# A Mamba-2 scan stage: y in four separate quarters, out projection in two passes, per-chunk arrays stored by chunk

## The edit

The order of TensorE's work in a scan chunk becomes one list, SORD, which also numbers the banks of the Z, S and Y products. The out projection, one pass of 16 steps with two 512-column matmuls each (O), becomes a pass A over the first 512 output columns with the sum of squares, and a pass B over the other 512. The norm's scale is made while B runs; each half is added to the residual by itself. Y0 to Y3, adjacent but for E steps before, stand apart, with out-projection steps between them. The buffer that takes silu(z) and is turned into y exists three times instead of twice, so its load waits for the chunk two before. The third buffer lies where the second feed-forward weight slot is, so the load of that slot moves from chunk 4 to the end of the scan. Last, the three arrays in memory are laid out by chunk: stores of the first stage now write pieces of 256 B, and loads of the scan read 4096 B a partition. The waits of the feed-forward stage on the last chunk count two increments for each chunk.

```diff
 WI = {}
 
 
+SORD = ("Z0 Z1 Z2 A0 A1 A2 E0 A3 A4 Z3 A5 S0 A6 E1 A7 S1 A8 A9 S2 Y0 A10 A11 E2 S3 A12 A13 A14 "
+        "A15 Y1 B0 B1 E3 B2 B3 B4 E4 Y2 B5 B6 B7 E5 B8 B9 B10 Y3 B11 B12 E6 B13 B14 E7 B15").split()
+
+
 def _mk_wi():
     n = 0
     for i in range(NCH):
-        for kind in ("Z", "S", "Y"):
-            if kind == "S" and i == NCH - 1:
-                continue
-            for q in range(4):
-                WI[(kind, i, q)] = n
+        for w in SORD:
+            if w[0] in "ZY" or (w[0] == "S" and i < NCH - 1):
+                WI[(w[0], i, int(w[1:]))] = n
                 n += 1
     return n
...
     fconst_h, smask_h = din("fconst", [128, 8]), din("smask", [128, 1])
     nwcol_h = din("nwcol", [128, NDC])
     out = nc.dram_tensor("out", [T, DM], F32, kind="ExternalOutput").ap()
-    sz_dram = dint("sz_dram", [16, 128, T], BF16)
-    xd_dram = dint("xd_dram", [16, 128, T], BF16)
-    x1_dram = dint("x1_dram", [16, 128, T], BF16)
+    sz_dram = dint("sz_dram", [NCH, 128, DIN], BF16)
+    xd_dram = dint("xd_dram", [NCH, 128, DIN], BF16)
+    x1_dram = dint("x1_dram", [NCH, 128, DIN], BF16)
     lam_dram = dint("lam_dram", [NCH, 96 * 128], BF16)
     xf_dram = dint("xf_dram", [128, NDC * T], BF16)
     h1_dram = dint("h1_dram", [T, DM])
...
     Gm = cv("Gm", OFF["Bp"], [128, T], BF16)
     eg = [cv(f"eg{q}", OFF["R_A"] + q * 8192, [128, 4096], BF16) for q in range(2)]
     x1 = [cv(f"x1_{q}", OFF["R_A"] + 16384 + q * 4096, [128, DIN], BF16) for q in range(2)]
-    yt = [cv(f"yt{q}", OFF["R_A"] + 24576 + q * 4096, [128, DIN], BF16) for q in range(2)]
+    yt = [cv(f"yt{q}", OFF["R_A"] + 24576 + q * 4096 if q < 2 else OFF["R_C"] + 16384,
+             [128, DIN], BF16) for q in range(3)]
     wout = cv("wout", OFF["R_B"], [128, 16 * DM], BF16)
     Zs = cv("Zs", OFF["R_D"] + 32768, [128, DIN], BF16)
     xh = [cv(f"xh{q}", OFF["R_F"] + q * 4096, [128, DM], F32) for q in range(2)]
...
     s_em, s_er, s_ee, s_eg = sem("s_em"), sem("s_er"), sem("s_ee"), sem("s_eg")
     s_wm, s_we, s_om, s_oe = sem("s_wm"), sem("s_we"), sem("s_om"), sem("s_oe")
     s_hb, s_hs, s_xw, s_xn = sem("s_hb"), sem("s_hs"), sem("s_xw"), sem("s_xn")
-    s_x1, s_sz, s_xh = [[sem(f"{n}{q}") for q in range(2)] for n in ("s_x1", "s_sz", "s_xh")]
+    s_x1, s_xh = [[sem(f"{n}{q}") for q in range(2)] for n in ("s_x1", "s_xh")]
+    s_sz = [sem(f"s_sz{q}") for q in range(3)]
     s_h1 = [sem("s_h10"), sem("s_h11")]
     s_dg, s_rr = sem("s_dg"), sem("s_rr")
...
                                         [[NDC * T, 128], [T, NDC], [1, 128]]),
                                 xfst[j % 2][:, :]).then_inc(s_xf[j % 2], 16)
 
+            def cmaj(d, f, c0, n):
+                return bass.AP(d.tensor, c0 * 128 * DIN + f * 128,
+                               [[DIN, 128], [128 * DIN, n], [1, 128]])
+
             def x1_stores(k):
                 xi = XL.index(k)
                 for hf in range(2):
                     e.wait_ge(s_te, 2 * TL.index(k) + hf + 1)
                     sl = (2 * xi + hf) % 4
-                    e.dma_start(x1_dram[k - 19][:, hf * 1024:(hf + 1) * 1024],
+                    e.dma_start(cmaj(x1_dram, k - 19, 8 * hf, 8),
                                 xst[sl][:, :]).then_inc(s_xs[sl], 16)
 
             def xd_store(j):
                 e.wait_ge(s_xd, j + 1)
-                e.dma_start(xd_dram[j], xdb[j % 2][:, :]).then_inc(s_xds[j % 2], 16)
+                e.dma_start(cmaj(xd_dram, j, 0, 16), xdb[j % 2][:, :]).then_inc(s_xds[j % 2], 16)
 
             for s in range(RAMP, NST):
                 for k in PE_AFTER.get(s - 1, []):
...
                 if STEPS[s][0] == "z":
                     j = int(STEPS[s][1:])
                     e.wait_ge(s_ev, UORD[(s, 3)] + 1)
-                    e.dma_start(sz_dram[j], zt[j % 3][:, :]).then_inc(s_zo[j % 3], 16)
+                    e.dma_start(cmaj(sz_dram, j, 0, 16), zt[j % 3][:, :]).then_inc(s_zo[j % 3], 16)
                 if STEPS[s] == "c28":
                     e.wait_ge(s_dv, DV["la"])
                     for g in range(4):
...
                 xd_store(k - 19)
 
             def ld_x1(i):
-                e.dma_start(x1[i % 2][:, :], bass.AP(x1_dram.tensor, i * 128,
-                                                     [[T, 128], [128 * T, 16], [1, 128]])
+                e.dma_start(x1[i % 2][:, :], x1_dram[i]
                             ).then_inc(s_x1[i % 2], 16)
 
             def ld_sz(i):
-                e.dma_start(yt[i % 2][:, :], bass.AP(sz_dram.tensor, i * 128,
-                                                     [[T, 128], [128 * T, 16], [1, 128]])
-                            ).then_inc(s_sz[i % 2], 16)
+                e.dma_start(yt[i % 3][:, :], sz_dram[i]
+                            ).then_inc(s_sz[i % 3], 16)
 
             def ld_xd(i):
-                e.dma_start(xdc[i % 2][:, :], bass.AP(xd_dram.tensor, i * 128,
-                                                      [[T, 128], [128 * T, 16], [1, 128]])
+                e.dma_start(xdc[i % 2][:, :], xd_dram[i]
                             ).then_inc(s_xc[i % 2], 16)
 
             def ld_xh(i):
...
                                     [[4096, 3], [1, 2048]])).then_inc(s_rb[hf], 16)
 
             def st_h1(i):
-                e.wait_ge(s_oe, i + 1)
+                e.wait_ge(s_oe, 2 * i + 2)
                 e.dma_start(h1_dram[ts(i), :], xh[i % 2][:, :]).then_inc(s_h1[i % 2], 16)
 
             for q in range(4):
...
                     ld_rb(i + 2, 0)
                 if i >= 1:
                     if i + 1 < NCH:
-                        e.wait_ge(s_om, i)
+                        if i >= 2:
+                            e.wait_ge(s_om, 2 * (i - 1))
                         ld_sz(i + 1)
                         e.wait_ge(s_yd, 2 * i)
                         ld_xd(i + 1)
...
                                             bass.AP(src.tensor, j * 128,
                                                     [[INTER2, 128], [128 * INTER2, NDC],
                                                      [1, 128]])).then_inc(f_w0[j], 16)
-                    if i == 4:
+                    if i == NCH - 1:
+                        e.wait_ge(s_om, 2 * (NCH - 1))
                         ffn_group(e, 0, 1, 1, w_g2, w_u2, INTER2)
             ffn_pool(e)
...
                 e.matmul(bank(n % 2), LA[0:99, ts(i)], RB[0:99, ts(q, 512)],
                          start=True, stop=True).then_inc(s_em, 1)
 
-            def op(i, f):
+            def oa(i, f):
                 if f == 0 and i:
-                    e.wait_ge(s_oe, i)
+                    e.wait_ge(s_oe, 2 * i - 1)
                 if f % 8 == 0:
                     e.wait_ge(s_yd, 2 * i + f // 8 + 1)
                 if i == 0:
                     e.wait_ge(s_wos, f + 1)
-                y = yt[i % 2][:, ts(f)]
+                y = yt[i % 3][:, ts(f)]
                 e.matmul(bank(4)[:, 0:128], y, y, start=(f == 0), stop=(f == 15))
-                for q in range(2):
-                    mm = e.matmul(bank(2 + q), y, wout[:, f * DM + q * 512:f * DM + (q + 1) * 512],
-                                  start=(f == 0), stop=(f == 15))
+                mm = e.matmul(bank(2), y, wout[:, f * DM:f * DM + 512],
+                              start=(f == 0), stop=(f == 15))
                 if f == 15:
                     mm.then_inc(s_om, 1)
 
-            order = "Z0 Z1 Z2 O0 O1 E0 O2 O3 Z3 S0 E1 S1 O4 O5 S2 E2 O6 O7 S3 O8 E3 O9 O10 O11 " \
-                    "E4 O12 O13 O14 E5 O15 Y0 E6 Y1 E7 Y2 Y3".split()
+            def ob(i, f):
+                if f == 0 and i:
+                    e.wait_ge(s_oe, 2 * i)
+                mm = e.matmul(bank(3), yt[i % 3][:, ts(f)],
+                              wout[:, f * DM + 512:(f + 1) * DM],
+                              start=(f == 0), stop=(f == 15))
+                if f == 15:
+                    mm.then_inc(s_om, 1)
+
             e.wait_ge(s_te, 2 * len(TL))
             e.wait_ge(s_me, len(MISC))
             for q in range(8):
                 ex(0, q)
             for i in range(NCH + 1):
-                for w in order:
+                for w in SORD:
                     a, q = w[0], int(w[1:])
-                    if a == "O" and i >= 1:
-                        op(i - 1, q)
+                    if a == "A" and i >= 1:
+                        oa(i - 1, q)
+                    if a == "B" and i >= 1:
+                        ob(i - 1, q)
                     if a == "E" and i + 1 < NCH:
                         ex(i + 1, q)
                     if a == "Z" and i < NCH:
...
                     if q == 3 and i < NCH - 1:
                         e.wait_ge(s_we, WI[("S", i, 3)] + 1)
                         e.activation(Hbf[:, :], Hst[:, :], AF.Copy).then_inc(s_hb, 1)
-                    if q == 5 and i >= 1:
+                    if q == 4 and i >= 1:
                         e.wait_ge(s_dg, 2 * i)
                         e.activation(rs[:, 1:2], rs[:, 0:1], AF.Ln, bias=EPS_RMS,
```

(46 more changed lines are left out.)

## The program it belongs to

```python
xn = layernorm(x)
def mamba2_mixer(u):                        # u = rmsnorm(xn) * norm_w
    z, xBC, dt = split(u @ in_proj_w.T)     # 2048, 2304, 32 columns
    x, B, C = split(silu(causal_conv4(xBC) + conv_b))
    dt = softplus(dt + dt_bias); dA = exp(dt * -exp(A_log))
    # for each step t:  h = h * dA_t + dt_t * B_t * x_t ;  y_t = h . C_t
    y = scan(...) + D * x
    y = rmsnorm(y * silu(z), ssm_norm_w)    # norm over 2048
    return y @ out_proj_w.T                 # 2048 -> 1024
h = xn + mamba2_mixer(...)
attn = h + ffn1(rmsnorm(h))                 # 1024 -> 2752 -> 1024, gated
out = x + attn + ffn2(xn)                   # 1024 -> 3072 -> 1024, int weights
```

## Baseline

| what | value |
|---|---|
| median of 3 runs | 1993.2 us (1991.89 to 1999.54) |
| profiled execution, its own time | 2006.04 us |
| its span, slowest core | 2004.4 us (cores 1983.6 to 2004.4) |
| TensorE busy | 1783.6 us, 89% of the span |
| VectorE, ScalarE, GpSimd busy | 965.7, 672.5, 387.7 us |
| packets of memory traffic | 208415, of which 135072 under 512 B |
| scan stage, first to last out-projection matmul | 667.7 to 1009.6 us |
| granted TensorE clock, mean of the slowest core | 0.924 |

### One profiled run, no edit

How to read it: one execution, slowest core, us unless ns; L and a number is a source line. 1 busy time by engine, 2 the same in 40 slices (tenths; PEclk the granted TensorE clock), 3 DMA queues, 4 the chain that set the end, 5 groups by cost and what they waited for, 6 DMA issues and landing times.

```text
span 2004.4 us, 26444 instructions; the slowest of 8 cores (1983.6 to 2004.4 us)
## 1 busy us (share of the span) xinstructions
PE 1783.6 (89%) x9470; PEld 842.1 (42%) x9470; DVE 965.7 (48%) x1129; ACT 672.5 (34%) x1003; POOL 387.7 (19%) x227
## 2 busy tenths in 40 slices
PE   4674878999994878899989899999999999999999
PEld 2332444544441333344434344444444444444443
DVE  5586999799975667677623332121111212121111
ACT  4475756555444544555423221110000111111000
POOL 2473312337651211111012120000000000000000
PEclk9887899998885787798989999999999999999999
DMA  8352211348645876455437668225423822211332
GB/s 198 96 125 60 54 22 23 74 118 187 156 127 169 127 149 169 107 130 134 108 112 198 152 208 151 43 43 126 149 104 102 131 32 43 42 17 29 105 110 100
DMA packets 208415, 216.78 MB, mean 108 GB/s; under 512 B 135072, under 2 KB 160288, under 8 KB 207680
## 3 DMA queue, kind: packets, MB, share of 16 engines
q1 hardware_dynamic: 161184, 161.41, 26.3%
q0 software_dynamic: 47104, 53.68, 18.6%
HBM read 201.23 MB, written 67.50 MB: 134 GB/s over the span
## 4 chain that ended last, share of the span: by engine, by line
PE 70%; DVE 9%; issue 8%; DMA 6%; ACT 3%; POOL 1%; SPq 1%; DVEq 0%; ACTq 0%; POOLq 0%
PE PB L461 29%; PE PB L481 16%; PE PB L838 12%; PE PB L1009 3%; PE PB L981 2%; PE PB L977 2%; PE PB L877 1%; PE PB L996 1%; DMA s_dram<-F_xp 1%; DMA h_dram<-xh 1%; DVE xst L1318 1%; DVE acc L1291 1%; DVE ctm L1295 1%; DVE Hst L1520 1%; DMA xin_p<-x_pre 1%
## 5 line engine op out<-in xcount | busy, mean ns | idle before, releaser
L461 PE MATMUL PB<-F_x,F_w 128*128 128x512 bf16 (+1 forms) x2944 | 642.9, 381 | 8.5 <-DVE F_h L551 8.5
L461 PEld LDWEIGHTS PB<-F_x,F_w 128*128 128x128 bf16 (+1 forms) x2944 | 289.0, 98 | 355.1 <-issue 15.4
L551 DVE TENSOR_TENSOR F_h<-F_h,PB 128x512 bf16<-128x512 bf16 (+1 forms) x184 | 126.5, 688 | 480.7 <-PE PB L461 428.4
L515 ACT ACTIVATE F_h<-PB 128x512 bf16<-128x512 f32 (+1 forms) x184 | 109.8, 597 | 655.1 <-PE PB L461 655.0
L838 PE MATMUL PB<-hown,wr 128*128 128x512 bf16 x1088 | 261.5, 405 | 6.2 <-ACT raw L1082 6.2
L558 DVE SCALAR_TENSOR_TENSOR F_io<-PB,F_io 128x1024 f32<-128x1024 f32 x32 | 39.2, 1225 | 282.9 <-PE PB L481 282.9
L838 PEld LDWEIGHTS PB<-hown,wr 128*128 128x128 bf16 x1088 | 111.1, 103 | 147.5 <-issue 76.2
L1009 PE MATMUL PB<-wout,yt 128*128 128x512 bf16 x512 | 152.9, 412 | 0.0
L838 PE MATMUL PB<-hpre,wr 128*128 128x512 bf16 x544 | 139.0, 408 | 8.8 <-ACT hpre L1056 5.5
L1185 ACT ACTIVATE PB<-PB 128x512 f32<-128x512 f32 x128 | 74.4, 582 | 163.2 <-PE PB L996 163.2
L791 POOL TENSOR_TENSOR xw<-x,fw 128x2048 bf16<-128x2048 bf16 x15 | 57.8, 3853 | 307.8 <-PE PB L966 161.6
(11 more groups left out here) (158 smaller groups left out, 2127.0 us busy)
## 6 DMA issues: line engine op xcount, KB each, us to landing
F_io<-s_dram SPq DMA_DIRECT2D x32, 512.0 KB, 3.8
wr<-w_in POOLq DMA_DIRECT2D x51, 256.0 KB, 4.5
F_w<-w_g POOLq DMA_DIRECT2D x10, 1024.0 KB, 11.9
F_w<-w_u POOLq DMA_DIRECT2D x10, 1024.0 KB, 17.7
xin_p<-x_pre SPq DMA_DIRECT2D x16, 512.0 KB, 4.7
xin_o<-x_own SPq DMA_DIRECT2D x16, 512.0 KB, 4.3
sz_dram<-zt SPq DMA_DIRECT2D x16, 512.0 KB, 4.1
x_dram<-xst SPq DMA_DIRECT2D x32, 256.0 KB, 4.0
```

The costliest lines, as they stand in the source:

```text
L461: mm = e.matmul(pr[0:kw, ts(j, 512)], w[:, o:o + kw], xs, start=(dc == 0), stop=(dc == NDC - 1))
L515: e.activation(HH[tg][0:kw, o:o + 512], pairs[u % 3][0:kw, 0:512], AF.Silu, scale=SCL if n == 0 else 1.0).then_inc(f_si, 1)
L551: e.tensor_tensor(HH[tg][0:kw, o:o + 512], HH[tg][0:kw, o:o + 512], pairs[u % 3][0:kw, 512:1024], ALU.mult).then_inc(f_rel, 1)
```

## Expected

TensorE was taken to set the pace of the scan, about 340 us. Gains of 35 + 5 less 20 given back make 20 us, so 1973, put at 1975 us for scattered stores; range 1953 to 1998.

## Timing with the edit

New time over old: 1.041, so slower.

The changed kernel takes 2083.7 us (median of 4 runs, 2071.6 to 2112.0) against 1995.4 us in the same set of runs: a ratio of 1.041, interval 1.036 to 1.046. It is 4.1% slower; the forecast was 1% faster. Some executions of every kernel here show a lower granted clock on the cores of one die and take longer; the ratios leave them out, the medians don't (of the four, 2112.0 us is one). The profiled execution took 2078.0 us, with a span of 2076.5 us against 2004.4.

What follows compares the result with a forecast made beforehand.

Steps and rivals of the forecast that it cites:

- what is given back: Scan: Z3, S0 and S2 wait for their banks, 1 to 1.5 us a chunk, 16 to 24 us lost.
- The waits that would go: Scan: TensorE's waits for ScalarE's E banks (21.5 us) and the decay row (9.4) end; some 35 us over 16 chunks.
- The start of the scan: Scan start: a load's issue held the queue 6.55 us and TensorE idled 13.6 us; 5 us taken as gain.
- The clock: Scan: TensorE's matmuls stay the same, so only idle time and its effect on the clock can change; no size given.
- Scattered stores: First stage: 256 B stores may delay weight loads; with 2 us bank waits a chunk, about 2010 us; slower chance 0.14.
- The feed-forward load that moved: Second feed-forward weight slot's load, moved to the scan's end: claimed to have time enough; no cost put.

Runs made afterwards that it cites:

- E2: Not a run itself: TensorE's matmul for the next chunk's decays. Its run: changed kernel with this matmul moved from behind A11 to ahead of Y0; 2012.6 us, ratio 1.006.
- both moves: Changed kernel with E2 ahead of Y0 and the out projection's second half eviction behind the next chunk's first three Z evictions; ratio 1.0049 to the kernel before.

## Looking back

### Why the prediction was wrong

The forecast was 1975 us; the kernel took 2083.7. The step that failed is the sum of what is given back, 16 to 24 us. It counted waits at Z3, S0 and S2 and put nothing for Y1, where TensorE came to wait 54.0 us. The main cause of the slower time is that wait, a chain of queues that no step of the forecast held. In the new list TensorE issues the E2 matmul (decays of the next chunk) behind Y0. ScalarE takes banks as relu 2, exp 1, so exp 1 waits for E2; VectorE's first mask waits for exp 1; and that mask stands in VectorE's queue ahead of the eviction of the state product S2, whose bank TensorE needs for Y1. TensorE idled 54.0 us ahead of Y in all, where it had idled 0.1 us before the change. With nothing but E2 moved ahead of Y0, the wait was zero and the ratio to the kernel before fell from 1.041 to 1.006, 70 us. That is more than the wait itself, as TensorE's granted clock in the scan also rose, from 0.87 to 0.93, and its busy time fell by 18 us. With the list as changed and the mask behind the evictions instead, the wait was 0.4 us and the ratio 1.011.

GpSimd deepened that wait. Where the mask ran together with GpSimd's multiplication, as around 860 us of the changed kernel, it took 3.25 us instead of 0.69, and Y1 waited 4.19 us. Where GpSimd started later, Y1 waited 1.63 us: the difference, 2.56, is that of the two masks. Nine of the chunks from 656 us on were of the first kind, so by an estimate (9 x 2.56) some 23 of the 54 us come from that meeting. This is read from the chunks of one trace; no run moved GpSimd's work alone. The Trainium skill, "SBUF — State Buffer", section "Who interferes with whom", says that a VectorE tensor_tensor with two SBUF inputs contends with a GpSimd instruction that reads SBUF, and one with a single SBUF input doesn't. The trace agrees: the mask reads two SBUF tiles, and in the kernel with E2 ahead of Y0, where GpSimd multiplied from 855.20 to 858.82, the evictions of PSUM banks that began at 855.54 and 857.50 took 0.68 and 0.69 us.

Step by step, what the forecast said:

- **The waits that would go** (30.9 us in 300, 35 in all, of TensorE for ScalarE's E banks and for the decay row). This failed as well. The forecast read that ScalarE stood for the sum of squares and took that for the cause of TensorE's wait. ScalarE's wait did go, from 20.1 us in 300 to 0.7 in the changed kernel and to a single one of 8.5 with E2 ahead of Y0. TensorE's for the E banks was 30.1 us over the scan before, 20.5 with the layout alone, 17.5 in the changed kernel, where TensorE stood at Y1 instead, and 28.1 once E2 stood ahead of Y0. In that last kernel it had changed its form, from 15 waits of up to 4.7 us to 36 of up to 0.9 in 300 us. The E steps now lie two or three steps of pass B apart (E3 B2 B3 B4 E4, E6 B13 B14 E7), steps that follow each other by 0.22 us at the higher clock, while ScalarE needs 0.58 + 0.59 us for a bank less their overlap. That this spacing is the reason is read from the list and the rows; no run changed it. The wait for the decay row did shrink, from 9.4 to 3.0 us with the layout alone.
- **The start of the scan** (5 us). The stretch from the last in-projection matmul to the E matmul that waits for the decay row went from 36.0 to 31.5 us in the changed kernel. With the layout alone on the kernel before it was 38.9 us, so these profiles don't show that the contiguous loads brought the gain.
- **What is given back** (16 to 24 us, at Z3, S0 and S2). This is the step that failed most. It looked at the banks behind the state's decay and not at Y1's. What it did look at was right in its cause and somewhat too small: TensorE's wait for the Z evictions rose from 1.7 to 30.0 us over the scan, while S0 and S2 waited no longer than before (their group 2.8 us before, 0.7 in the changed kernel). Moving the half eviction behind the Z evictions took 11.6 us off. With the chain cut and all else as changed, the kernel was still 0.6% slower than before, so the forecast would have had the wrong sign without the chain too.
- **The clock.** The forecast named it as something that idle time acts on and put no term for it. It moved: in the scan TensorE's granted clock was 0.84 with the layout alone and 0.93 with the reordering and the chain cut.
- **Scattered stores** (the strongest way to a slower time, at 2010 us with the bank waits). The layout as a whole, these stores with the contiguous loads, was 0.35% faster, with the DMA engines nearly full in the first stage. Whether the stores alone cost something that the loads gave back was not run.
- **The feed-forward load that moved** was said to have time enough. It didn't quite: with E2 ahead of Y0 TensorE waited 15.1 us at the start of the feed-forward stage, and 8.4 with two buffers and the load back at chunk 4. The time was the same, as the scan was 6.6 us longer with two buffers (one profile each).

From the ratios of one set of runs, the layout alone (0.9965) and the change without the chain (1.006), the reordering costs about 0.95%, 19 us, beyond the chain. The two profiles agree with that. Both scans began at 654.4 us; the reordered one took 354.8 us instead of 341.3, and its feed-forward matmuls 3 us more. In the scan TensorE idled 29 us more, as much as its waits ahead of the Z matmuls grew (6.3 us with the layout alone, 35.2 reordered), and was busy 16 us less at the higher clock. Which part of the reordering, the two passes or the quarters set apart, brings those waits no run separates, beyond the 11.6 us of the half eviction.

Why was the chain missed? Every link in it existed before. The mask already stood ahead of S2's eviction, and relu 2 already ran ahead of exp 1. But E2 came right behind S2 in the old list, and Y1 only 17 entries later, so there was nothing to see: no row of before showed TensorE waiting for that eviction. The Trainium skill, "PSUM — Partial Sum Buffer", section "Engine vs sequencer instructions", says that the queues of ScalarE, VectorE and GpSimd are strict first in, first out. The timeline agrees: in the chunk around 860 us VectorE stood idle 3.43 us at the mask while S2 lay ready.

### What to carry to other kernels

When one engine's list is reordered, write out for each entry that was moved what the other engines' fixed lists put between its result and the next thing the first engine needs from them, including their lookahead (here relu one bank ahead of exp). A wait that doesn't show in the old profile can still be the binding one in the new order. And an eviction that frees a bank should not stand in a queue behind work for the next chunk: with E2 left where it was, moving the mask behind the evictions took the ratio from 1.041 to 1.011. An engine's wait is not the wait of the engine it feeds. ScalarE stood 20.1 us in 300 for the sum of squares, and when that wait had shrunk to one of 8.5 us and the chain was cut, TensorE waited for ScalarE as long as before (21.5 and 22.5 us in 300). VectorE stood 23.6 us for the norm's scale, and when that wait was moved away, TensorE's waits in those 300 us fell by 4 us at Z3 and rose by 3 at Y.

### What the runs showed of the hardware that was not expected

- Stores in pieces of 256 B cost less than feared. With the new layout alone and 80805 packets under 512 B instead of 2918 in 180 us of the first stage, the hardware queue's share rose from 31.9% to 57.5%, and the last in-projection matmul came no later: at 592.4 us instead of 608.7, and at 599 to 604 us in the reordered kernels (one core each).
- More idle time went with a higher granted clock of TensorE in some kernels, and not in all. Over the scan the kernel before had TensorE busy 302 of 342.5 us at a mean of 0.86, and the kernel with the layout alone 309 of 342 at 0.84. With E2 ahead of Y0 it was busy 293 of 355.5 us at 0.93, and with the second half eviction moved as well 278 of 348 at 0.98 (29 matmul records are missing there, and 28 in the changed kernel). But the changed kernel itself, idle most of all (busy 312 of 417), had 0.87. At full granted clock (853 to 857 us of the kernel with E2 ahead of Y0) a 128-column matmul of the sum of squares is recorded at 0.22 us, and at half (850.1 to 851.9) at 0.31. So part of the idle time of the reordered kernels was paid back by a faster clock; what raised the clock was not tested.

The scans behind these figures, in the order kernel before, layout alone, and both moves (columns: stretch and its length, then the busy time of TensorE, weight load, VectorE, ScalarE and GpSimd, the granted clock, the DMA engines' share and GB/s):

```profile
667.50:1010.00 342.50, 302.26 (x1715) 138.25 (x1715) 235.81 (x323) 171.12 (x284) 52.34 (x15) 0.86 0.55 131
654.00:996.00 342.00, 308.84 (x1715) 140.24 (x1716) 235.55 (x323) 171.20 (x284) 52.60 (x15) 0.84 0.45 131
656.00:1004.00 348.00, 277.51 (x1686) 128.94 (x1717) 242.51 (x342) 169.36 (x288) 48.85 (x15) 0.98 0.41 127
```

The same columns for the changed kernel and for the one with E2 ahead of Y0 alone:

```profile
656.00:1073.00 417.00, 311.52 (x1687) 138.63 (x1718) 258.70 (x342) 169.72 (x288) 49.05 (x15) 0.87 0.31 103
654.00:1009.50 355.50, 293.25 (x1715) 132.62 (x1715) 231.42 (x341) 169.58 (x288) 48.98 (x15) 0.93 0.41 124
```
